# First gates' sums moved behind the first key-major product, last queries of the second attention moved among its first score blocks

## The edit

The sums of pair 1 are taken out of the place ahead of the first query-major block and entered in `BETWEEN0` at unit 0; ScalarE's copy of them, `mod_rows(1)`, moves behind its first exponential. The sums' place in the order of bank T moves behind `mx0.0`. Query groups 2 and 3 leave `BETWEEN1` at units 0 and 1 and are made behind query-major blocks 4 and 6, ahead of the first key-major unit; ScalarE copies them before the first maxima, and VectorE makes their low part behind block 9, where it was block 13.

```diff
-BETWEEN0 = [ (3, "mx", 1), (6, "mx", 2), (9, "ms", 2),
+BETWEEN0 = [(0, "ms", 1),  (3, "mx", 1), (6, "mx", 2), (9, "ms", 2),
             (14, "mx", 3), (22, "mx", 4), (23, "pk", 0), (25, "ms", 3),]
 UNITS1 = KV * len(KM1)
 
-BETWEEN1 = [(0, "q", 2), (1, "mx", 0, 1), (1, "q", 3), (4, "sk", 1, 2), (5, "sq", 2, 0), (6, "sq", 2, 1),
+BETWEEN1 = [(1, "mx", 0, 1), (4, "sk", 1, 2), (5, "sq", 2, 0), (6, "sq", 2, 1),
...
-    add("sq0.0", "T", 2), add("sk0.0", "A", 4), add("ms1", "T"), add("sk0.1", "K0", 4), add("sq0.1", "K1", 2)
+    add("sq0.0", "T", 2), add("sk0.0", "A", 4), add("sk0.1", "K0", 4), add("sq0.1", "K1", 2)
...
@@ ScalarE @@
                 copy(QS0[0:STACK, s, :], "sq0.1", bank("sq0.1")[0:STACK, :])
-            mod_rows(1)
...
+            queries_high(1)
             maxima1(0, 0)
...
@@ VectorE @@
-                if n == 13:
+                if n == 9:
                     low_part("q1.1", qp_lo[:, 2:4, :], qp_hi[:, 2:4, :])
...
@@ TensorE @@
             value_block0(1)
-            mod_sums(1)
             for n in range(ahead0(-1)):
                 query_major0(n)
...
                 elif n in (4, 5):
                     query_stack1(1, n - 4)
+                if n in (4, 6):
+                    queries1(2 + (n == 6))
                 if n == 7:
                     maxima_turned1(0, 0)
```

## The program it belongs to

```python
mod = (_silu(L0_c) @ L0_wmod).reshape(L0_c.shape[0], 6, 1, -1)
sa, ca, ga, sb, cb, gb = (mod[:, 0], mod[:, 1], mod[:, 2], mod[:, 3], mod[:, 4], mod[:, 5])
ga = (2 * (ga >= 0) - 1) * jnp.maximum(jnp.abs(ga), 0.25)   # gates, gb likewise
h = _layernorm(x, axis=-1) * (1 + ca) + sa
x = x + ga * _L0_attn_ref(h, ...)      # 8 heads of 8, 512 tokens
...
# second layer, attention: 32 query heads of 16, 8 key heads, causal, blocks of 256 positions in the
# original shape; here on 512 tokens
q = (x @ wq).reshape(b, s, NH, HD)
k = (x @ wk).reshape(b, s, NKV, HD)
v = (x @ wv).reshape(b, s, NKV, HD)
scores = jnp.einsum('bihd,bjhd->bhij', q, k) * SCALE
attn = jax.nn.softmax(jnp.where(causal, scores, min), axis=-1)
out = jnp.einsum('bhij,bjhd->bihd', attn, v)
```

## Where the time went without the edit

| what | value |
|---|---|
| time, median of 2 runs | 235.68 us (234.15 to 237.22) |
| the profiled execution, its own time | 234.21 us |
| its span, slowest core (5) | 232.4 us |
| spans of cores 0 to 7 | 230.5, 232.0, 229.8, 228.3, 229.2, 232.4, 230.2, 229.7 us |
| mean granted TensorE clock of cores 0 to 7 | 0.983, 0.976, 0.985, 0.983, 0.985, 0.978, 0.970, 0.962 |
| busy TensorE, VectorE, ScalarE, GpSimd | 204.2 (88%), 122.7 (53%), 92.8 (40%), 80.7 us (35%) |

### One profiled run, no edit

The page is one execution under the profiler, slowest core; times in us unless marked ns, Lnnn a source line. Parts: engine busy times, 40 slices in busy tenths (PEclk is TensorE's granted clock), DMA queues, the critical chain, the costliest instruction groups (busy, mean ns, idle before and its releaser), DMA issues. The chain is left out here.

```text
span 232.4 us, 3913 instructions; the slowest of 8 cores (228.3 to 232.4 us)
## 1 busy us (share of the span) xinstructions
PE 204.2 (88%) x1468; PEld 137.3 (59%) x1468; DVE 122.7 (53%) x345; ACT 92.8 (40%) x177; POOL 80.7 (35%) x110
## 2 busy tenths in 40 slices
PE   4869987999995997999899799799898999987994
PEld 4636563544442565886697568467465566536782
DVE  1602478547383178868861593574765400018642
ACT  4804474356826122120212454576453677201110
POOL 6700032000999045501230001439999200303500
PEclk9999999599998899999999999999999999999999
DMA  7898895749983720081148100081000200000002
GB/s 149 265 284 284 233 336 170 213 145 147 237 152 99 234 86 0 0 300 64 28 98 294 80 0 3 1 282 36 1 0 3 91 4 0 3 0 0 3 0 90
DMA packets 13912, 25.66 MB, mean 110 GB/s; under 512 B 2033, under 2 KB 5125, under 8 KB 13894
## 3 DMA queue, kind: packets, MB, share of 16 engines
q1 hardware_dynamic: 13606, 25.40, 37.8%
q10 hardware_dynamic: 288, 0.01, 0.1%
HBM read 24.34 MB, written 0.54 MB: 107 GB/s over the span
## 5 line engine op out<-in xcount | busy, mean ns | idle before, releaser
L764 ACT ACTIVATE PR<-K 128x512 f32<-128x512 f32 (+2 forms) x48 | 24.3, 527 | 15.3 <-PE K L1501 15.1
L892 DVE TENSOR_REDUCE mpad<-X 128x1 f32<-128x512 f32 x32 | 20.8, 687 | 11.8 <-PE X L1174 11.8
L1478 PE MATMUL X<-KS,QS 96*128 96x512 f32 (+1 forms) x64 | 21.3, 384 | 5.0 <-DVE mpad L1020 4.0
L678 ACT ACTIVATE PR<-K 128x512 f32<-128x512 f32 x32 | 18.1, 598 | 9.8 <-PE K L1192 9.6
L1020 DVE CUSTOM_DVE_ANT_0 war<-X,maskq 128x384 f32<-128x384 f32 (+3 forms) x32 | 15.0, 488 | 12.8 <-PE X L1478 12.5
L1192 PE MATMUL K<-QS,KS 128*128 128x512 f32 x32 | 15.8, 503 | 4.0 <-ACT PR L678 2.4
L1499 PE MATMUL K<-QS,KS 128*128 128x512 f32 (+2 forms) x48 | 18.7, 413 | 0.0
L1020 DVE CUSTOM_DVE_ANT_0 wqk<-X,maskq 128x512 f32<-128x512 f32 (+3 forms) x32 | 15.0, 489 | 5.3 <-PE X L1478 5.1
L474 POOL TENSOR_TENSOR vareps<-mv,epscol 128x1 f32<-128x1 f32 x14 | 2.7, 190 | 43.2 <-DVE mv L799 43.2
L1478 PEld LDWEIGHTS X<-KS,QS 96*128 96x128 f32 x64 | 10.8, 192 | 9.5 <-DVE mpad L1020 8.5
L1106 PE MATMUL K<-ident 128*128 128x128 f32 x74 | 12.5, 328 | 3.4 <-POOL mpad L464 3.4
(11 more groups left out here) (289 smaller groups left out, 441.5 us busy)
## 6 DMA issues: line engine op xcount, KB each, us to landing
wmod<-in_wmod SPq DMA_DIRECT2D x10, 1024.0 KB, 13.1
wmod<-in_wmod SPq DMA_DIRECT2D x4, 512.0 KB, 9.5
wmod<-mod_rows SPq DMA_DIRECT2D x3, 512.0 KB, 4.7
x<-in_x SPq DMA_DIRECT2D x4, 256.0 KB, 4.2
wbase<-in_wbase SPq DMA_DIRECT2D x1, 1024.0 KB, 14.3
gate<-mod_rows SPq DMA_DIRECT2D x2, 512.0 KB, 6.2
wq<-in_wq SPq DMA_DIRECT2D x1, 1024.0 KB, 11.3
wo<-in_wo SPq DMA_DIRECT2D x4, 256.0 KB, 12.2
```

The source lines that it names most:

```text
L678: act.activation(pr_slots[:, u % PR_SLOTS, :], bank(f"e0.{u}")[:, :], ACT.Exp).then_inc(drain(f"e0.{u}"), 1)
L764: act.activation(PR[:, kh % 2, o:o + w], bank(f"e1.{u}")[:, 0:w], ACT.Exp, scale=HD1 ** -0.5)\
L892: dve.tensor_reduce(maxima_of(s % 2, 0)[:, qt, k:k + 1], bank(job)[:, :], AX.X, ALU.max).then_inc(drain(job), 1)
L1478: mm = pe.matmul(bank(job)[:, o:o + w], QS[0:STACK, g, pr, tq, :], KS[0:STACK, 2 * g + k, 0:w], start=True, stop=True)
```

## Timing with the edit

The kernel now needs 1.6% more time.

The kernel is slower. The changed kernel took 238.1 us (median) and the kernel before, run in turn with it, 234.8 us; the ratio is 1.0158, with a 95% interval from 1.012 to 1.0195, so some 3.7 us.

The account below looks back on a forecast made before the run. TensorE was taken to bound the kernel (204.2 of 232.4 us busy). First attention 0 and second +0.5 us made +0.5 us on a core; with the faster earlier run near the profiled 234.2 us, 235.8 us was forecast, range 233.0 to 238.4.

Parts of the forecast that it names:

- the second attention was put at +0.5 us: Second attention, query groups 2 and 3 moved forward: a net cost of 0.5 us on a core.
- the uncovered wait: Second attention, before key-major unit 2: without the second query group covering VectorE's maxima, unit 2 about 1 us later.
- gave half of that back: Second attention, behind unit 2: half of the 1 us delay comes back, since VectorE has the low part behind it.
- The low part of VectorE (0.69 us) ahead of the maxima: Second attention: VectorE's 0.69 us low part now stands ahead of the maxima that unit 2 needs.
- 3.9 us less 1.3 us of idle time: Second attention, ahead of the key-major loop: 3.9 us of query products enter a stretch with about 1.3 us of TensorE idle.
- The first attention: about 0 was forecast: First attention, the gates' sums moved: -0.7 to +1 us, likeliest 0.
- a gain of about 0.7 us: First attention: moved sums cover TensorE's idle time while VectorE catches up with the X banks, about 0.7 us.
- the gates' row would land in memory about 1 us later: First attention: if the row lands about 1 us later, TensorE's 2.4 us stall on the slowest core takes back the gain.

## Looking back

### Why the prediction was wrong

**The outcome.** About no change was forecast, half a microsecond slower, and the kernel became 1.6% slower, some 3.7 us. The cause is the move of the last query products of the second attention. Done alone, that move made the kernel 1.66% slower (1.02 to 2.31%), and the other half of the change, done alone, 0.13% (-0.36 to 0.62%). The products used to run behind the first two key-major units, while VectorE and ScalarE finished the maxima for unit 2, the third key-major product. Without them TensorE waits there in short pieces, 1.8 of 6 us in all on core 5, and then its granted clock falls from 2.4 to 1.2 GHz, for 3 to 14 us and on most cores for 7 to 10 us. With eleven idle products of 128 columns in those waits, and all else as moved, the clock stayed at 2.4 GHz there and the loss was gone, or all but about 1 us of it (ratio 1.0001, 0.9956 to 1.0045; medians of 234.4 and 233.1 us).

**The step that failed: the second attention was put at +0.5 us.** It cost about 3 us on a core that had no other disturbance: the stage, from its first query-major block to its last key-major product, took 70.1 us instead of 67.1 us. The prediction saw the uncovered wait, and priced it at 1 us: key-major unit 2 did come 1.3 us later. It then gave half of that back, because VectorE would be further on behind it; with the idle products in place about 1.1 us were still missing at the end of the stage. And it left out the clock altogether, which was the larger term: 1.9 us, the difference between 70.1 us and the 68.2 us of the kernel with idle products. The two terms make the 3.0 us. With the move alone, the half clock lasted longer on the slowest core, and its stage took 71.3 us, 4.2 us more than before, of which 3.1 us are the clock.

**The time itself** was 238.1 us, inside the stated 233.0 to 238.4 us. That says little for the forecast, since the range was wide enough for the 3 us between the two runs that it started from; the difference between the kernels is what it had wrong.

**The low part of VectorE (0.69 us) ahead of the maxima** was one of the terms named. Put back behind block 13, it moved the turn of the second maxima by 0.35 us, the clock still fell on all eight cores, and the kernel was still 1.16% slower (0.81 to 1.51%). It adds to the wait and does not make it. With one of the two query groups left behind unit 0 the fall there was gone, and the kernel was 0.45% slower than before (0.08 to 0.82%): 1.95 us of products are enough cover to keep the clock.

**What the loop gave back was lost again.** 3.9 us of TensorE's work were taken out of the key-major loop. From its first to its last product it took 60.5 us before, 60.6 to 60.7 us with the work moved on the cores with the least, and 58.8 us with the work moved and the clock kept by idle products. So some 1.7 of the 3.9 us would have come back, the rest stayed as wait, and the half clock took the 1.7 us too. Ahead of the loop the same work cost about 2.9 us (9.4 instead of 6.5 us), since some of it ran in idle time; the prediction had 3.9 us less 1.3 us of idle time there.

**The first attention: about 0 was forecast, and 0 came** (ratio 1.0013, 0.9964 to 1.0062, with this half of the change alone), but not by the mechanism named, so this term came out right by luck. The forecast was a gain of about 0.7 us, and that the gates' row would land in memory about 1 us later and lengthen TensorE's stall on ScalarE by that. The gates' row was fetched back at 51.5 us on the slowest core of after, against 50.5 us on that of before, but the row behind it, the one that the stall waits for, landed no later (ScalarE went on at 70.4 us, before at 71.4 us). The stall grew from 2.4 to 5.5 us because TensorE arrived earlier. The gain ahead of it was larger than forecast: about 1.3 us on the cores that do not stall, and about 2.4 us more where TensorE had been at half clock, which the prediction left out here as well. With the sums ahead of the score blocks, TensorE was busy for 4.12 of 5 us behind its first key-major products on core 5, and then the clock was 0.50 for the 5 us from 41 to 46 us. This fall is on five of the eight cores before, on 14 of the 32 cores of the other kernels with the sums in that place, and on none of the 24 cores of the three kernels that have the sums behind the first key-major product. With a buffer of its own for the row that ScalarE had to wait to write, the stall was gone from every core and this half of the change ran at 0.9863 of the kernel before (0.979 to 0.9936).

The row is small, and the sync queue still waited 10.4 us for its copy to memory, issued behind the weights' loads (four of the output projection were issued in the 5 us ahead of it). The Trainium skill, "DMA: Bandwidth & Descriptors", section "Queues, rings and completion order", says that on each engine the descriptors of a queue's ring are consumed in their order. The trace fits that, with 10.4 us for a row of 4 KB; no run here took the loads away to test it.

**The clock** is at its two levels here, 1.00 and 0.50, and the same key-major product of 512 columns, that of unit 4, shows both: 0.40 us before at the one and 0.63 us after at the other. The Trainium skill, "TensorE: Matmul & The Clock Gate", section "HAM oscillation — how this bites in real kernels", describes waits between groups of products that send the engine back to half rate, so that the next group starts slow. The trace agrees in what follows the waits and differs in their length: the page's are waits of some 3 to 5 us for transfers, and no single wait in the hole here was over 0.7 us.

### What to carry to other kernels

Before small work is moved away from a dependent step, look at what it covered: the engine that finishes the chain sets how much other work must stand there, and one of two pieces may be enough. Where moving work opens a row of short waits on TensorE, price the clock behind them too; here it cost more (1.9 us, and 3.1 us on the slowest core) than the delay itself (1.1 us). It works the other way as well: the gates' sums, moved to where TensorE waited in short pieces, kept a clock that used to fall. And a gain ahead of a wait for a transfer counts only up to that wait: find the core whose transfer lands last first.

### What was not expected of the hardware

With both query groups moved, waits of TensorE of 0.2 to 0.7 us, together 1.8 of 6 us on core 5, came ahead of a fall to half clock on all eight cores, at the same point of the program. With one query group kept behind unit 0, TensorE was busy for just 2.05 of 3 us in the same place, but for 5.61 of the 6 us ahead of them, and the clock stayed at 1.00. With both groups moved and VectorE's low part back behind block 13 it was 2.18 of 3 us behind 5.14 of 6 us, and the clock fell.

Idle products of 128 columns kept the clock, though they stood only in the waits and delayed unit 2 by no more than about 0.2 us (14.0 us behind the first query-major block, 13.8 us without them).
